# A graph network with windowed LSTMs: all engines' instruction orders replaced, and the split of the cell operations between VectorE, ScalarE and GpSimd with them

**Trace summary.** One profiled execution on the slowest core, in us unless ns is written; L12 is line 12 of the kernel. 1 busy time (PEld: TensorE's weight loads), 2 busy tenths in 40 slices (PEclk: granted clock), 3 DMA queues, 4 the chain that ended last, 5 costly groups with the idle time before them and its releaser, 6 DMA issues.

```text
span 759.7 us, 15038 instructions
## 1 busy us (share of the span) xinstructions
PE 734.0 (97%) x5398; PEld 488.9 (64%) x5398; DVE 700.5 (92%) x1789; ACT 648.8 (85%) x1343; POOL 174.4 (23%) x167
## 2 busy tenths in 40 slices
PE   8999999999999999999999999999999999999995
PEld 6665444655686567656765686568656865656783
DVE  6999899798999999999999999999999999887798
ACT  6998998698789978996899789978997898798775
POOL 4553000203121402140214021403040304012014
PEclk9999999999999999999999999999999999999998
DMA  6551100101000120012001200120011001000002
GB/s 194 183 178 43 56 1 0 56 1 57 1 2 2 42 70 2 1 43 70 3 1 43 70 2 1 43 70 1 2 50 63 2 1 56 1 1 1 1 2 110
DMA packets 16921, 28.97 MB, mean 38 GB/s; under 512 B 2384, under 2 KB 3536, under 8 KB 16848
## 3 DMA queue, kind: packets, MB, share of 16 engines
q1 hardware_dynamic: 16848, 28.02, 11.3%
HBM read 19.62 MB, written 8.39 MB: 37 GB/s over the span
## 4 chain that ended last, share of the span: by engine, by line
PE 71%; DVE 20%; ACT 4%; POOL 3%; issue 2%; DVEq 0%; ACTq 0%; POOLq 0%
PE ps L571 69%; DVE z L1117 3%; DVE lst_y L1085 3%; POOL lmv_y L1255 3%; DVE z L1213 2%; PE ps L742 1%; DVE lmv_y L1110 1%; DVE gbuf_x L1149 1%; DVE z L1158 1%; ACT gbuf_x L870 1%; ACT z L870 1%; DVE z L958 1%; DVE z L1149 1%; ACT gbuf_y L870 1%; DVE z L1154 1%
## 5 line engine op out<-in xcount | busy, mean ns | idle before, releaser
L571 PE MATMUL ps<-z,W 128*128 128x256 f16 (+2 forms) x1872 | 310.3, 318 | 1.8 <-DVE z L1158 1.2
L571 PEld LDWEIGHTS ps<-z,W 128*128 128x128 f16 x1872 | 177.6, 98 | 104.7 <-DVE z L1158 3.3
L870 ACT ACTIVATE gbuf_y<-ps,gbias 128x256 f32<-128x256 f32 (+1 forms) x252 | 113.3, 497 | 13.0 <-PE ps L571 10.8
L870 ACT ACTIVATE gbuf_x<-ps,gbias 128x512 f32<-128x512 f32 (+2 forms) x194 | 120.2, 660 | 4.6 <-PE ps L571 4.3
L571 PE MATMUL ps<-hst_y,W 128*128 128x256 f16 (+1 forms) x840 | 115.0, 286 | 0.3 <-DVE hst_y L1158 0.3
L870 ACT ACTIVATE z<-ps,gbias 128x336 f32<-128x336 f32 (+2 forms) x178 | 90.7, 561 | 14.0 <-PE ps L571 13.4
L571 PEld LDWEIGHTS ps<-hst_y,W 128*128 128x128 f16 x840 | 81.3, 98 | 23.9 <-DVE hst_y L1158 1.4
L571 PE MATMUL ps<-hst_x,W 128*128 128x512 f16 (+2 forms) x312 | 60.9, 343 | 0.4 <-DVE hst_x L1158 0.2
L571 PE MATMUL ps<-z,hst_x 128*128 128x512 f32 x128 | 55.2, 593 | 0.8 <-ACT z L838 0.8
L571 PE MATMUL ps<-gbuf_y,hst_x 128*128 128x512 f16 x208 | 50.1, 379 | 0.9 <-DVE gbuf_y L958 0.9
L838 ACT ACTIVATE z<-z,bn 128x512 f32<-128x512 f32 x64 | 47.8, 798 | 2.8 <-DVE bn L999 2.8
(11 more groups left out here) (171 smaller groups left out, 1410.9 us busy)
## 6 DMA issues: line engine op xcount, KB each, us to landing
gbuf_y<-in_xn_dram SPq DMA_DIRECT2D x32, 256.0 KB, 2.8
z<-in_xn_dram SPq DMA_DIRECT2D x32, 256.0 KB, 3.4
out_dram<-z SPq DMA_DIRECT2D x32, 256.0 KB, 2.0
gbuf_x<-in_WihT_dram SPq DMA_DIRECT2D x4, 256.0 KB, 3.1
gbuf_x<-in_WhhT_dram SPq DMA_DIRECT2D x4, 256.0 KB, 3.2
hst_x<-in_W1T_dram SPq DMA_DIRECT2D x1, 128.0 KB, 2.2
hst_x<-in_W2T_dram SPq DMA_DIRECT2D x1, 128.0 KB, 3.0
wg<-in_Wg_dram SPq DMA_DIRECT2D x2, 64.0 KB, 2.6
```

The source lines that it names most:

```text
L571: return pe.matmul(o, w, m, start=start, stop=stop, skip_group_check=True)
L870: a(gate_buf(u, q), gate_bank(g, u, q), ACT.Tanh if q == "g" else ACT.Sigmoid, bias=gbias[:, at:at + 1], scale=scale).then_inc(g_a[t], 1)
```

**Starting point.**

| | before |
|---|---|
| median of 3 | 761.74 us (761.59 to 763.02) |
| profiled execution | 761.58 us, span 759.7 us |
| TensorE matmul busy | 734.0 us (97%), granted clock 0.996 |
| VectorE busy | 700.5 us (92%), 1789 instructions |
| ScalarE busy | 648.8 us (85%), 1343 instructions |
| GpSimd busy | 174.4 us (23%), 167 instructions |

**Computes.**

```python
# x: (128, 128, 128) = batch, node, feature; adj: (128, 128); all f32
def _L0_gnn_ref(features, A, W1, b1, g1, be1, W2, b2, g2, be2):
    ...
    A_hat = A_norm * dinv[:, None] * dinv[None, :]
    agg = jnp.einsum('nm,bmd->bnd', A_hat, features)
    x = agg.reshape(-1, d)
    h = jax.nn.relu(_batchnorm(x @ W1.T + b1, g1, be1))
    out = h @ W2.T + b2
    out = _batchnorm(out, g2, be2)
    return out.reshape(b, n, -1)

def _L1_gnn_ref(x, adj, Wg0, bg0, Wg1, bg1, Wih, Whh, bih, bhh):
    ...
        def step(carry, x_t):
            h, c = carry
            g = x_t @ Wih.T + h @ Whh.T + bias
            i, f, gg, o = jnp.split(g, 4, axis=-1)
            c = jax.nn.sigmoid(f) * c + jax.nn.sigmoid(i) * jnp.tanh(gg)
            h = jax.nn.sigmoid(o) * jnp.tanh(c)
            return ((h, c), None)
    ...
    h = jax.nn.relu(jnp.einsum('ts,bsh->bth', adj, x @ Wg0 + bg0))
    h = jax.nn.relu(jnp.einsum('ts,bsh->bth', adj, h @ Wg1 + bg1))
    for p in range(1, MAX_SKIP + 1):          # p = 1, 2, 3, 4
        nw = Tv // p
        wins = h[:, :nw * p, :].reshape(Bv * nw, p, Hd)
        last = _lstm_last(Wih[p - 1], Whh[p - 1], bih[p - 1], bhh[p - 1], wins)
        idx = jnp.arange(nw) * p + (p - 1)
        h = h.at[:, idx, :].set(last.reshape(Bv, nw, Hd))
    return h

x = _layernorm(x + _L0_gnn_ref(x, adj, ...), axis=-1)
x = _layernorm(x + _L1_gnn_ref(x, adj, ...), axis=-1)
```

**Patch.** All four orders (first, loop and last turn) are replaced. No operation is added, removed or resized; some change engine. In one of the six equal turns GpSimd takes 15 operations before and 17 after, ScalarE takes all eight evictions `agg1` and `lin1` instead of six of them, and `apply2.2 apply2.3`, the last VectorE steps of a turn, are followed by `c1.310 Lagg1.0` on VectorE instead of `agg1.0 Lagg1.0` there beside `c1.310 c1.311` on GpSimd. Left out of the diff here are the orders of the first and the last turn of TensorE, ScalarE and VectorE.

```diff
 PE_LOOP = """
     agg1.0 agg1.1 agg1.2 input.310 agg1.3 input.311 input.320 lin1.0 lin1.1 hidden.320 lin1.2 norm1.0 input.321
-    hidden.321 lin2.0 norm1.1 input.330 hidden.330 norm1.2 lin2.1 input.331 lin1.3 hidden.331 norm1.3 lin2.2 agg2.0
-    input.410 lin2.3 input.411 agg2.1 input.420 agg2.2 hidden.420 agg2.3 input.421 hidden.421 input.110 input.430
-    hidden.430 input.111 input.431 hidden.431 input.112 input.113 input.440 hidden.440 input.210 input.441
-    hidden.441 input.211 norm2.0 norm2.1 input.220 hidden.220 norm2.2 norm2.3 input.221 hidden.221"""
+    hidden.321 norm1.1 lin2.0 input.330 hidden.330 norm1.2 lin1.3 lin2.1 input.331 hidden.331 agg2.0 norm1.3
+    input.410 lin2.2 lin2.3 agg2.1 input.411 input.420 hidden.420 agg2.2 input.421 hidden.421 agg2.3 input.430
+    input.110 hidden.430 input.111 input.431 hidden.431 input.112 input.113 input.440 hidden.440 input.210
+    input.441 hidden.441 input.211 norm2.0 norm2.1 input.220 hidden.220 norm2.2 norm2.3 input.221 hidden.221"""
...
 ACT_LOOP = """
-    gates.310.igo gates.311.igo agg1.1 agg1.2 tanh.310 agg1.3 yT.0 lin1.0 tanh.311 gates.320.fi lin1.1 gates.320.g
-    yT.1 gates.320.o tanh.320 yT.2 gates.321.fig lin2.0 gates.321.o gates.330.fi tanh.321 gates.330.go yT.3 lin2.1
-    tanh.330 lin1.3 gates.331.figo tanh.331 lin2.2 gates.410.i agg2.0 gates.410.go gates.411.ig tanh.410
-    gates.411.o agg2.1 hi.410 tanh.411 lin2.3 gates.420.fi agg2.2 gates.420.g hi.411 gates.420.o agg2.3 tanh.420
-    hi.420 gates.421.fig gates.110.i gates.421.o gates.110.go tanh.421 gates.430.fig tanh.110 gates.111.i
-    gates.430.o gates.111.go gates.431.fig tanh.111 tanh.430 gates.112.igo tanh.431 gates.113.i gates.431.o
-    gates.113.go tanh.112 gates.440.f tanh.113 gates.440.ig gates.210.i hi.112 gates.440.o hi.113 tanh.440
-    gates.210.g gates.441.fig gates.210.o tanh.210 gates.211.ig hi.210 tanh.441 gates.211.o gates.441.o tanh.211
-    apply1.2 gates.220.f hi.211 gates.220.ig apply1.3 gates.220.o apply2.0 tanh.220 gates.221.fig hi.220
-    gates.221.o tanh.221 apply2.1"""
+    gates.310.igo agg1.0 gates.311.igo tanh.310 agg1.1 yT.0 agg1.2 tanh.311 lin1.0 yT.1 gates.320.fi hi.311 lin1.1
+    gates.320.go agg1.3 tanh.320 gates.321.fig lin1.2 yT.2 gates.321.o lin2.0 gates.330.fi tanh.321 gates.330.g
+    lin1.3 yT.3 gates.330.o lin2.1 tanh.330 gates.331.f hi.330 gates.331.igo agg2.0 tanh.331 gates.410.ig tanh.410
+    lin2.2 gates.410.o gates.411.igo lin2.3 tanh.411 agg2.1 gates.420.figo gates.421.f agg2.2 gates.421.i tanh.420
+    gates.421.go agg2.3 tanh.421 gates.110.igo gates.430.fig hi.421 tanh.110 gates.111.i gates.430.o gates.111.go
+    tanh.430 gates.431.fig tanh.111 gates.112.igo gates.113.i gates.431.o tanh.431 gates.113.go tanh.112 tanh.113
+    gates.440.figo hi.113 gates.210.igo gates.441.fi tanh.440 gates.441.g tanh.210 gates.211.ig tanh.441
+    gates.211.o hi.210 gates.441.o tanh.211 apply1.2 hi.441 hi.211 gates.220.fig apply1.3 gates.220.o tanh.220
+    apply2.0 gates.221.fig hi.220 gates.221.o tanh.221 apply2.1"""
...
 DVE_LOOP = """
-    agg1.0 Lagg1.0 Lagg1.1 h.310 hi.310 lo.310 Lagg1.2 h.311 Lagg1.3 Llin1.0 hi.311 ig.320 Llin1.1 cell.320 lo.311
-    sum1.0 stats1.0 h.320 lin1.2 ig.321 hi.320 lo.320 fc.321 Llin1.2 cell.321 sum1.1 fc.330 stats1.1 h.321 ig.330
-    cell.330 moments1.0.a hi.321 sum1.2 Llin2.0 h.330 hi.330 Llin1.3 moments1.0.b fc.331 ig.331 lo.330 cell.331
-    sum1.3 moments1.0.c h.331 hi.331 lo.331 Llin2.1 c1.410 Llin2.2 c1.411 h.410 moments1.0.e apply1.0 lo.410 h.411
-    Llin2.3 agg2.0 stats1.2 ig.420 lo.411 cell.420 agg2.1 h.420 agg2.2 agg2.3 stats1.3 moments1.1.a ig.421 cell.421
-    apply1.1 c1.110 moments1.1.b moments1.1.c ig.430 h.421 h.110 hi.421 lo.421 cell.430 c1.111 hi.110 fc.431
-    moments1.1.e ig.431 h.111 cell.431 lo.110 hi.111 h.430 c1.112 hi.430 lo.430 lo.111 h.431 c1.113 hi.431 h.112
-    fc.440 lo.431 h.113 ig.440 cell.440 lo.112 lo.113 h.440 fc.441 c1.210 hi.440 ig.441 lo.440 cell.441 h.210
-    sum2.0 stats2.0 lo.210 h.441 h.211 sum2.1 hi.441 stats2.1 moments2.0.a moments2.0.b moments2.0.c fc.220 ig.220
-    cell.220 moments2.0.e sum2.2 sum2.3 stats2.2 stats2.3 moments2.1.a h.220 fc.221 moments2.1.b ig.221
-    moments2.1.c cell.221 lo.220 h.221 moments2.1.e hi.221 lo.221 apply2.2 apply2.3"""
+    c1.310 Lagg1.0 h.310 Lagg1.1 hi.310 lo.310 h.311 Llin1.0 Lagg1.2 sum1.0 ig.320 cell.320 Llin1.1 h.320 fc.321
+    hi.320 Lagg1.3 sum1.1 ig.321 cell.321 Llin1.2 stats1.0 Llin2.0 stats1.1 moments1.0.a h.321 ig.330 hi.321
+    cell.330 moments1.0.b lo.321 sum1.2 stats1.2 h.330 Llin1.3 Llin2.1 lo.330 ig.331 cell.331 sum1.3 h.331 hi.331
+    c1.410 lo.331 h.410 hi.410 lo.410 moments1.0.c Llin2.2 h.411 agg2.0 fc.420 hi.411 stats1.3 Llin2.3 ig.420
+    moments1.1.a cell.420 agg2.1 agg2.2 h.420 moments1.0.e ig.421 hi.420 cell.421 agg2.3 apply1.0 h.421
+    moments1.1.b fc.430 lo.421 ig.430 h.110 cell.430 apply1.1 hi.110 c1.111 h.430 hi.430 fc.431 lo.430 ig.431
+    lo.110 cell.431 h.111 hi.111 c1.112 moments1.1.c lo.111 c1.113 h.431 h.112 moments1.1.e hi.431 hi.112 h.113
+    ig.440 fc.440 lo.431 cell.440 lo.112 lo.113 c1.210 fc.441 h.440 hi.440 ig.441 lo.440 cell.441 h.210 sum2.0
+    sum2.1 stats2.0 h.441 lo.210 h.211 stats2.1 moments2.0.a moments2.0.b lo.211 moments2.0.c fc.220 ig.220
+    cell.220 sum2.2 moments2.0.e sum2.3 stats2.2 stats2.3 h.220 fc.221 moments2.1.a moments2.1.b ig.221
+    moments2.1.c cell.221 lo.220 h.221 hi.221 moments2.1.e lo.221 apply2.2 apply2.3"""
...
 POOL_FIRST = """
-    moments1.0-.d moments1.1-.d moments1.2-.d moments1.3-.d moments1.0.d c1.211 moments1.1.d lo.211"""
+    moments1.0-.d moments1.1-.d moments1.2-.d moments1.3-.d c1.110 c1.211 moments1.0.d moments1.1.d"""
 POOL_LOOP = """
-    c1.310 c1.311 fc.320 lo.321 moments1.0.d fc.420 fc.421 lo.420 fc.430 moments1.1.d c1.211 lo.441 moments2.0.d
-    lo.211 moments2.1.d"""
+    c1.311 fc.320 lo.311 lo.320 fc.330 fc.331 c1.411 moments1.0.d lo.411 fc.421 lo.420 c1.110 moments1.1.d c1.211
+    lo.441 moments2.0.d moments2.1.d"""
 POOL_LAST = """
-    c1.310 c1.311 fc.320 lo.321 c1.211 lo.211 fc.420 fc.421 lo.310+ lo.420 fc.430 lo.441 fc.430+ lo.430+ fc.431+
-    moments2.0.d moments2.1.d lo.441+ moments2.0+.d moments2.1+.d moments2.2+.d moments2.3+.d"""
+    c1.311 fc.320 lo.311 lo.320 c1.110 fc.330 c1.211 fc.331 c1.411 lo.411 lo.420 fc.421 lo.310+ c1.311+ lo.311+
+    fc.330+ lo.330+ c1.411+ fc.421+ lo.420+ lo.441 moments2.0.d fc.440+ moments2.1.d lo.441+ moments2.0+.d
+    moments2.1+.d moments2.2+.d moments2.3+.d"""
 
 
 AWAY = {
-    "c1": {"p": {"211", "310", "311"}},
-    "fc": {"p": {"320", "420", "421", "430", "430+", "431+"}},
-    "hi": {"a": {"112", "113", "210", "211", "220", "310+", "311+", "330+", "410", "411", "420", "420+", "421+", "430+", "431+"}},
-    "lo": {"p": {"211", "310+", "321", "420", "430+", "441", "441+"}},
+    "c1": {"p": {"110", "211", "311", "311+", "411", "411+"}},
+    "fc": {"p": {"320", "330", "330+", "331", "421", "421+", "440+"}},
+    "hi": {"a": {"113", "210", "211", "220", "311", "320+", "321+", "330", "330+", "420+", "421", "421+", "430+", "431+", "441", "441+"}},
+    "lo": {"p": {"310+", "311", "311+", "320", "330+", "411", "420", "420+", "441", "441+"}},
     "x1h": {},
     "x1l": {},
-    "agg1": {"a": {1, 2, 3}},
-    "lin1": {"a": {0, 1, 3}},
+    "agg1": {"a": {0, 1, 2, 3}},
+    "lin1": {"a": {0, 1, 2, 3}},
     "lin2": {"a": {0, 1, 2, 3}},
-    "apply1": {"a": {"0-", "1-", 2, "2-", 3}},
+    "apply1": {"a": {"0-", 2, 3}},
     "apply2": {"a": {0, "0+", 1, "1+"}},
 }
 
```

More of the change, by code:

```diff
@@ L106 @@
 PE_FIRST = """
-    norm1.0- norm1.1- norm1.2- norm1.3- warm.9 warm.9 agg1.0 agg1.1 agg1.2 lin1.0 agg1.3 lin1.1 lin2.0 lin1.2
-    lin2.1 agg2.0 lin1.3 lin2.2 norm1.0 agg2.1 input.110 agg2.2 norm1.1 lin2.3 input.111 agg2.3 input.112 input.113
-    norm1.2 input.210 norm1.3 input.211 input.220 hidden.220 input.221 hidden.221"""
+    norm1.0- norm1.1- norm1.2- norm1.3- warm.9 warm.9 agg1.0 agg1.1 agg1.2 lin1.0 lin1.1 agg1.3 lin2.0 lin1.2
+    lin2.1 agg2.0 lin1.3 lin2.2 agg2.1 norm1.0 input.110 norm1.1 lin2.3 agg2.2 input.111 agg2.3 input.112 input.113
@@ L110 @@
+    input.210 norm1.2 norm1.3 input.211 input.220 hidden.220 input.221 hidden.221"""
 PE_LOOP = """
     agg1.0 agg1.1 agg1.2 input.310 agg1.3 input.311 input.320 lin1.0 lin1.1 hidden.320 lin1.2 norm1.0 input.321
-    hidden.321 lin2.0 norm1.1 input.330 hidden.330 norm1.2 lin2.1 input.331 lin1.3 hidden.331 norm1.3 lin2.2 agg2.0
-    input.410 lin2.3 input.411 agg2.1 input.420 agg2.2 hidden.420 agg2.3 input.421 hidden.421 input.110 input.430
-    hidden.430 input.111 input.431 hidden.431 input.112 input.113 input.440 hidden.440 input.210 input.441
@@ L116 @@
 PE_LAST = """
[L117 to L121, removed]
+    agg1.0 agg1.1 agg1.2 input.310 agg1.3 input.311 input.320 lin1.0 lin1.1 lin1.2 lin2.0 lin1.3 lin2.1 hidden.320
@@ L122 @@
+    lin2.2 agg2.0 agg2.1 lin2.3 agg2.2 input.321 agg2.3 hidden.321 input.110 input.111 input.112 input.330
```

(93 more changed lines are left out.)

**Estimate beforehand.** The prediction took TensorE to bound the kernel, busy 73.06 of 75 us in an equal turn. Its sum was 761.7 - 6.6 + 1.1 = 756.2 us, range 751.5 to 762.0.

**Outcome.**

| | before | after |
|---|---|---|
| median of 4 | 762.37 us (761.59 to 763.02) | 746.02 us (744.88 to 746.09) |
| span of the profiled execution | 759.7 us | 743.8 us |
| TensorE matmul busy | 734.0 us | 729.0 us |
| VectorE / ScalarE / GpSimd busy | 700.5 / 648.8 / 174.4 us | 677.6 / 653.5 / 194.1 us |

What follows compares the result with a forecast made beforehand.

Steps and rivals of the forecast that it cites:

- 1.1 us taken off: Whole program: a debit against the gain for new short waits, from more GpSimd operations and a fuller ScalarE; 1.1 us.
- TensorE as the bound: Equal turn: TensorE is busy 73.06 of 75 us, so at most the remaining 2 us can go.
- The wait before `lin1.0`: TensorE's wait for the low part of agg1.0 falls from 1.39 to about 0.3 us; six turns give 6.6 us.
- The waits for thread x's gates, which the change leaves: TensorE's other waits, for thread x's gates, 2.4 us in all, were claimed to stay.
- TensorE had hardly a wait there to lose: Elsewhere in a turn: VectorE's work falls too, but TensorE has hardly a wait to lose; no gain counted.
- the way to the other side: New GpSimd steps in the LSTM recurrence make TensorE wait 0.8 us twice more per turn: 764.7 us; slower 0.14.

**Why the prediction was wrong in size and right in mechanism.**

**The main cause.** TensorE bounds this kernel, and its idle time per turn is what can be saved. Of the causes that a run isolated in the 16.3 us, the largest is a collision: two GpSimd products ran beside eight VectorE applies (the `tensor_scalar` steps of `apply2.2` and `apply2.3`, from SBUF to SBUF), stretched them from 2.14 to 3.34 us, and made TensorE wait before `lin1.0` in six turns. Holding GpSimd back behind the applies, with nothing else changed, took the kernel from 761.9 to 754.9 us. A second collision of the same kind gave 1.5 us when it was removed alone, and the two together 8.5 us. Against the 15.9 us of the two profiled executions, the forecast net gain of 5.5 us was short in four places: 2.7 us before `lin1.0`, 3.8 at `agg1.0`, 2.8 elsewhere, and 1.1 us taken off for nothing.

**TensorE as the bound: right, but read short.** The prediction took 2 us per turn as the most that could go, from 73.06 us busy in a stretch of 75. From the second on, the equal turns were 75.6 to 76.0 us long and are 73.1 to 73.4 now: 2.2 to 2.9 us went. Busy time with modelled matmul ends hides 0.16 us of every stall and the whole of the shorter ones. The intervals between starts give 2.74 us of stall in a turn before and 0.15 after.

**The wait before `lin1.0`: mechanism right, term too small.** Forecast were applies of 2.24 us and a wait down from 1.39 to 0.3 us, 6.6 us in six turns. The applies take 2.14 us. The wait was really 1.55 us and went to zero, 9.3 us, because the applies also start 0.67 us earlier in the turn, and because the eviction ahead of the low part is gone to ScalarE. Moving that eviction and one other alone, collisions kept, brought 4.9 us, almost all of it from this wait (1.55 to 0.79 us).

**"The waits for thread x's gates, which the change leaves": this step failed.** The prediction put at nothing what the change does to TensorE's 2.4 us of waits at `agg1.0`, the first matmuls of a turn. They (0.64 us per turn by the starts, 3.8 in six turns) were the end of a chain that began with a collision too: `moments2.0.e`, a VectorE product of 8 columns, took 1.11 instead of 0.16 us beside `lo.211`, GpSimd's subtraction of 512 columns; `apply2.0` on ScalarE waited 0.54 us for it, and the gates behind it released `agg1.0`. The change takes `lo.211` off GpSimd, and the wait is gone in each of these six turns. With that operation alone moved the kernel took 760.4 us instead of 761.9; the wait went, but 0.31 us came back a few microseconds later, at `input.310`.

**"TensorE had hardly a wait there to lose", said of the rest of a turn: wrong, by 2.8 us in all.** The stall before `input.310`, 0.21 us in each of six turns, went too, and other short ones with it. The last turn became 3.2 us shorter: 2.4 are the stalls at its start, as in the turns before it, and the rest are stalls of 0.1 to 0.6 us, most of them near its end.

**The 1.1 us taken off for new waits, and the way to the other side: neither came.** The way to the other side was that the new GpSimd steps would make TensorE wait 0.8 us twice more per turn. GpSimd works 19.4 instead of 17.1 us per turn, and in the equal turns no wait of TensorE or VectorE for it is listed. The sum erred twice to the same side: too small a gain, and a debit with no row behind it.

**What stays open.** Ending the two collisions and moving the evictions `agg1.0` and `lin1.2` to ScalarE, on the kernel before, gave 9.2 us together (752.8 from 762.0). The remaining 7 us, about 1.0 per turn from the second equal one on and 2.5 in the last turn, belong to the new orders and the other moves, and no run isolated which of them. The traces show where they lie: the kernel with these three edits alone still has 1.1 us of stalls in a turn, 0.52 of them before `input.310` and 0.32 before `hidden.320`, against 0.15 us in all in the kernel after. The evictions' move is needed inside the new orders: with `agg1.0` and `lin1.2` put back on VectorE there, the kernel took 752.0 instead of 746.0 us. The new VectorE order has only 0.4 us to spare before `lin1.0`.

**What to carry to other kernels.**

When one engine is nearly full, follow each of its repeated waits back until an instruction appears that takes longer than its twins elsewhere in the trace. Compare the mean of a group with single instances: a tiny operation at 1.11 us among twins at 0.16 was a collision here, and one added wait, which held GpSimd back, was worth more than moving two evictions (7.0 us against 4.9). Moving work off the second engine paid here where that work stood ahead of the step that the full engine waits for. And measure that engine's stalls by start-to-start intervals, since busy time counts short stalls as work.

**What the runs showed of the hardware.**

GpSimd and VectorE got in each other's way only in some pairs, and the order within the pair decided who was late. Over the trace of the kernel before I compared every VectorE instruction that overlaps a GpSimd one with its shape's usual time. Beside GpSimd's large two-operand ones, all 13 products of 8 columns were late by 0.50 us in the mean and at most by 0.96; of 25 applies from SBUF 12 were slowed. All of these began after GpSimd's instruction, while the 13 applies that were not slowed began before it. Here is a slowed apply 0.05 us behind GpSimd's product, and one that began before the next product:

```profile
414.30 0.89 POOL L1260 TENSOR_TENSOR cell_y<-gbuf_y 128x336 f32<-128x336 f32 x1 [1.64 <-ACT gbuf_y L870]
414.35 0.93 DVE L1117 TENSOR_SCALAR z<-z,lmv_y 128x128 f32<-128x128 f32 x1
...
415.46 0.33 DVE L1117 TENSOR_SCALAR z<-z,lmv_y 128x128 f32<-128x128 f32 x1
```

The other way round, GpSimd's subtraction of 512 columns at 479.87 us began while a VectorE product had 0.27 us to run, and took 0.13 us longer than its twins. None of 94 `BATCH_NORM_STATS2` from SBUF was slowed, and none of 63 low parts read from PSUM. The Trainium skill, "SBUF — State Buffer", section "Who interferes with whom", states this as a rule: a VectorE instruction with two SBUF inputs contends with a GpSimd one that reads SBUF, `tensor_scalar` can contend in its faster modes, and whichever starts second is held until the first is done. The collisions above agree with it: at 404.33 us the product ended 0.03 us after GpSimd's subtraction.

Unexpected was GpSimd's power of 8 columns: it is shown as 2.02 us long, yet VectorE's products of 512 columns beside it took their usual 0.69 us (25 of them, 0.007 us late in the mean), though about half of them began after it. Here the measurement differs from the same section of the Trainium skill, which has the first of the two keep the shared ports for its whole length. The shown length of this operation is not the time for which it blocks; what GpSimd does in that time no run shows.

The kernel after is not free of collisions. VectorE's short `moments1` steps still fall beside GpSimd's products, as here, with 0.53 us lost; the worst of them loses 1.08 us. TensorE, with 0.15 us of stalls in that turn, does not wait for them.

```profile
435.85 0.76 POOL L1258 TENSOR_TENSOR cell_y<-gbuf_y 128x256 f32<-128x256 f32 x1 [5.55 <-ACT gbuf_y L868]
435.94 0.69 DVE L1101 SCALAR_TENSOR_TENSOR lmv_x<-lmv_x 128x8 f32<-128x8 f32 x1
```
